# The order of the first loads and products in an eight-core attention kernel: input chunk before query-key weights, and copies moved from ScalarE to VectorE

### What is the reference?

```python
c_q = h_t @ W_DQ + b_DQ
c_kv = h_t @ W_DKV + b_DKV
q = concat([c_q @ W_UQ + b_UQ, c_q @ W_QR + b_QR])    # per head: 128 + 32
k = concat([c_kv @ W_UK + b_UK, h_t @ W_KR + b_KR])
v = c_kv @ W_UV + b_UV
attn = softmax(q k^T / sqrt(128 + 32))
x = layernorm(x + (attn v) @ W_O + b_O)
x = layernorm(x + (silu(x @ w_gate.T) * (x @ w_up.T)) @ w_down.T)
```

### What does the change do?

The first input chunk is issued first on ScalarE's queue, the query-key weights `qw` second on SyncE's. TensorE makes the latents and `keys(0)` first, then three `warm` products, then the products of the weights. The second to fourth chunks' keys are made in halves of 256 columns (`keys_part`), placed between the pieces. VectorE makes the three copies of the weight products and `q_hh` of head 0, which ScalarE made before. The first `warm` group has 7 products instead of 11, and the one in front of `rows(0)` goes; `values(0)` and `values(1)` move in front of the pieces of head 1.

```diff
-    WARM_START, WARM_ROW, WARM_NORM = 11, 1, 11
+    WARM_START, WARM_KEYS, WARM_ROW, WARM_NORM = 7, 3, 1, 11
...
             sp.dma_start(latw_sb[:, :], latw).then_inc(in_lat, 16)
-            for c in range(NC):
+            sp.dma_start(qw_sb[:, :], qw).then_inc(in_qw, 16)
+            for c in range(1, NC):
                 sp.dma_start(xT_sb[:, chunk(c)], xT[c]).then_inc(in_x[c], 16)
...
-            act.dma_start(qw_sb[:, :], qw).then_inc(in_qw, 16)
+            act.dma_start(xT_sb[:, chunk(0)], xT[0]).then_inc(in_x[0], 16)
             act.dma_start(wqr_sb[:, :, :], wqr).then_inc(in_qr, 16)
...
-            act.wait_ge(wq_ps, 1)
-            wq_out = misc[0:RB, 0:HEADS * RB].rearrange("p (h c) -> p h c", h=HEADS)
-            for r in range(2):
-                nc.scalar.copy(wq[:, :, r, 0:R], wq_out[:, :, 0:R]).then_inc(wq_ok, 1)
-            nc.scalar.copy(uw[:, :], wq_out[:, :, R]).then_inc(wq_ok, 1)
-
             act.wait_ge(cq_ps, 1)
             nc.scalar.activation(cq[:, :], ctx_ps[0:RB, 0:T], ...).then_inc(cq_ok, 1)
             keys_hi(0)
-            queries(0)
             keys_hi(1)
+            keys_f(0)
             keys_hi(2)
-            keys_f(0)
             keys_hi(3)
...
+            dve.wait_ge(wq_ps, 1)
+            wq_out = misc[0:RB, 0:HEADS * RB].rearrange("p (h c) -> p h c", h=HEADS)
+            for r in range(2):
+                nc.vector.tensor_copy(wq[:, :, r, 0:R], wq_out[:, :, 0:R]).then_inc(wq_ok, 1)
+            nc.vector.tensor_copy(uw[:, :], wq_out[:, :, R]).then_inc(wq_ok, 1)
+            dve.wait_ge(q_ps, 1)
+            nc.vector.tensor_copy(q_hh[:, head_cols(0)], query_ps(0)).then_inc(qhh_dve, 1)
             queries_lo(0)
             for n in range(HP):
                 maximum(n)
-                if n == 3:
+                if n == 5:
                     dve.wait_ge(u_ps, 1)
...
+            def keys_part(c, n):
+                pe.wait_ge(in_x[c], 16)
+                half = CH // 2
+                last = nc.tensor.matmul(bank(c)[:, n * half:(n + 1) * half], wk_sb,
+                                        xT_sb[:, c * CH + n * half:c * CH + (n + 1) * half], start=True, stop=True)
+                if n:
+                    last.then_inc(k_ps, 1)
...
+            pe.wait_ge(in_lat, 16)
+            pe.wait_ge(in_x[0], 16)
+            nc.tensor.matmul(ctx_ps[0:RB, 0:T], wdq_sb, xT_sb[:, 0:T], ...).then_inc(cq_ps, 1)
+            keys(0)
+            warm(bank(4), WARM_KEYS)
             pe.wait_ge(in_qw, 16)
             for h in range(HEADS):
                 last = nc.tensor.matmul(misc[0:RB, h * RB:(h + 1) * RB], uq_sb[:, h, :], uk_sb[:, h, :], ...)
             last.then_inc(wq_ps, 1)
-            pe.wait_ge(in_lat, 16)
-            pe.wait_ge(in_x[0], 16)
-            nc.tensor.matmul(ctx_ps[0:RB, 0:T], wdq_sb, xT_sb[:, 0:T], ...).then_inc(cq_ps, 1)
-            keys(0)
+            keys_part(1, 0)
...
             queries(0)
-            keys(1)
             piece(0)
             piece(1)
-            keys(2)
+            keys_part(1, 1)
+            keys_part(2, 0)
+            keys_part(2, 1)
             piece(2)
             piece(3)
+            keys_part(3, 0)
+            piece(4)
+            keys_part(3, 1)
+            piece(5)
             query_biases()
-            keys(3)
-            piece(4)
-            piece(5)
+            piece(6)
             pe.wait_ge(u_ok, 1)
             queries(1)
-            piece(6)
             piece(7)
             output_weights(0, range(HEADS // 2))
-            for n in pieces_at[0][:PRE[0]]:
-                piece(n)
             values(0)
             values(1)
+            for n in pieces_at[0][:PRE[0]]:
+                piece(n)
-            warm(bank(0), WARM_ROW)
             rows(0)
             values(2)
             values(3)
```

More of the change, by code:

```diff
@@ L177, in attention_ffn @@
         val_ps, vals_ok = sem("val_ps"), sem("vals_ok")
+        qhh_dve = sem("qhh_dve")
         q_ps, qhh_ok, qhi_ok, qlo_ok, qhm_ok, qhm_pool = (
@@ L301, in queries_hi @@
             def queries_hi(hd):
-                pool.wait_ge(qhh_ok, hd + 1)
+                if hd:
+                    pool.wait_ge(qhh_ok, hd)
+                else:
+                    pool.wait_ge(qhh_dve, 1)
                 nc.gpsimd.tensor_copy(q_hl[0:FEAT, head_cols(hd)], q_hh[0:FEAT, head_cols(hd)]).then_inc(qhi_ok, 1)
@@ L487, in queries_lo @@
             def queries_lo(hd):
-                dve.wait_ge(qhh_ok, queries_due(hd))
+                if hd:
+                    dve.wait_ge(qhh_ok, hd)
+                else:
+                    dve.wait_ge(qhh_dve, 1)
                 nc.vector.tensor_tensor(q_hl[FEAT:P, head_cols(hd)], query_ps(hd)[FEAT:P, :], q_hh[FEAT:P, head_cols(hd)],
@@ L705, in piece @@
                 tile = hd * TT + t
-                pe.wait_ge(qhh_ok, hd + 1)
+                if hd:
+                    pe.wait_ge(qhh_ok, hd)
+                else:
+                    pe.wait_ge(qhh_dve, 1)
                 if n > 1:
@@ L830, in project_context @@
                                          ones[SUM:SUM + 1, 0:1], start=True, stop=True).then_inc(outp_ok, 1)
+            pe.wait_ge(in_lat, 16)
+            pe.wait_ge(in_x[0], 16)
+            nc.tensor.matmul(ctx_ps[0:RB, 0:T], wdq_sb, xT_sb[:, 0:T], start=True, stop=True).then_inc(cq_ps, 1)
+            keys(0)
+            warm(bank(4), WARM_KEYS)
             pe.wait_ge(in_qw, 16)
@@ L837, in _ @@
             last.then_inc(wq_ps, 1)
-            pe.wait_ge(in_lat, 16)
-            pe.wait_ge(in_x[0], 16)
-            nc.tensor.matmul(ctx_ps[0:RB, 0:T], wdq_sb, xT_sb[:, 0:T], start=True, stop=True).then_inc(cq_ps, 1)
-            keys(0)
+            keys_part(1, 0)
             pe.wait_ge(cq_ok, 1)
```

### What does the profiler show before the change?

One profiled execution on the slowest core, in us unless ns is written; L12 is line 12 of the kernel. 1 busy time (PEld: TensorE's weight loads), 2 busy tenths in 40 slices (PEclk: granted clock), 3 DMA queues, 4 the chain that ended last, 5 costly groups with the idle time before them and its releaser, 6 DMA issues.

```text
span 107.7 us, 2320 instructions; the slowest of 8 cores (106.1 to 107.7 us)
## 1 busy us (share of the span) xinstructions
PE 99.1 (92%) x867; PEld 70.8 (66%) x867; DVE 66.2 (62%) x157; ACT 55.2 (51%) x81; POOL 73.9 (69%) x86
## 2 busy tenths in 40 slices
PE   6969999999999999999999999999999999997920
PEld 2334546865897797688688868958877859562910
DVE  5201969396978489479668947958870021955551
ACT  3225763672476387566357628535644847911400
POOL 2026359908999979969978997996999899302020
PEclk9999999999999999999999999999999999999999
DMA  2999710010000000000000000001000000000001
GB/s 46 196 275 307 270 32 6 0 31 0 0 0 6 0 0 9 0 1 0 3 4 6 0 0 0 6 0 1 0 6 0 0 0 0 6 0 0 0 3 49
DMA packets 5983, 3.41 MB, mean 32 GB/s; under 512 B 4273, under 2 KB 5011, under 8 KB 5972
## 3 DMA queue, kind: packets, MB, share of 16 engines
q1 hardware_dynamic: 5784, 2.96, 11.6%
q10 hardware_dynamic: 188, 0.30, 0.9%
HBM read 2.88 MB, written 0.13 MB: 28 GB/s over the span
## 4 chain that ended last, share of the span: by engine, by line
PE 78%; issue 7%; DMA 6%; DVE 4%; ACT 1%; POOLq 1%; POOL 1%; SPq 0%; DVEq 0%
PE mscore L714 18%; PE ctx_ps L759 17%; PE score L750 14%; PE score L751 14%; DMA xT_sb<-in_xT 6%; PE score L650 3%; PE misc L822 3%; DVE mx_part L472 2%; PE ctx_ps L672 2%; PE misc L657 2%; PE score L664 1%; ACT p_f L438 1%; PE mscore L766 1%; POOLq L79 1%; POOL rstd L360 1%
## 5 line engine op out<-in xcount | busy, mean ns | idle before, releaser
L472 DVE TENSOR_REDUCE mx_part<-mscore 128x1 f32<-128x512 f32 x64 | 41.2, 686 | 14.3 <-PE mscore L714 13.8
L341 POOL TENSOR_TENSOR p_half<-p_f 128x512 f32<-128x512 f32 x30 | 39.1, 1304 | 4.1 <-ACT p_f L438 4.1
L438 ACT ACTIVATE p_f<-score 128x1024 f32<-128x1024 f32 x32 | 32.7, 1027 | 18.0 <-PE score L751 17.6
L750 PE MATMUL score<-q_hl,k_hi 128*128 128x256 f32 x128 | 32.5, 286 | 0.3 <-ACT p_f L438 0.3
L751 PE MATMUL score<-q_hm,k_lo 65*128 65x256 f32 x128 | 32.1, 284 | 0.0
L714 PE MATMUL mscore<-k_hi,q_hh 128*128 128x512 f32 x64 | 25.5, 447 | 0.6
L750 PEld LDWEIGHTS score<-q_hl,k_hi 128*128 128x128 f32 x128 | 24.4, 191 | 1.8 <-issue 1.2
L751 PEld LDWEIGHTS score<-q_hm,k_lo 65*128 65x128 f32 x128 | 24.4, 191 | 0.8
L350 POOL TENSOR_TENSOR p_fold<-p_half 128x256 f32<-128x256 f32 x30 | 22.3, 745 | 2.3
L759 PE MATMUL ctx_ps<-p_f,vals 128*32 128x256 f32 x256 | 18.9, 382 | 0.0
L714 PEld LDWEIGHTS mscore<-k_hi,q_hh 128*128 128x128 f32 x64 | 11.4, 188 | 9.7 <-issue 8.9
(11 more groups left out here) (108 smaller groups left out, 93.1 us busy)
## 6 DMA issues: line engine op xcount, KB each, us to landing
xT_sb<-in_xT SPq DMA_DIRECT2D x4, 256.0 KB, 6.8
vw_sb<-in_vw SPq DMA_DIRECT2D x1, 708.0 KB, 8.8
wint<-in_ffw SPq DMA_DIRECT2D x1, 576.0 KB, 9.9
qw_sb<-in_qw ACTq DMA_DIRECT2D x1, 264.0 KB, 3.6
q_hm<-shift SPq DMA_DIRECT2D x14, 0.5 KB, 2.0
den<-ctx_sb SPq DMA_DIRECT2D x14, 0.5 KB, 2.0
resid<-in_x SPq DMA_DIRECT2D x1, 128.0 KB, 8.9
out<-resid SPq DMA_DIRECT2D x2, 64.0 KB, 1.6
```

What stands on the lines that cost most here:

```text
L341: nc.gpsimd.tensor_tensor(p_half[g % 4][:, :], p_f[g % NP][:, 0:2 * T], p_f[g % NP][:, 2 * T:4 * T], ALU.add).then_inc(half_ok, 1)
L438: nc.scalar.activation(p_f[g % NP][:, :], score[g % 2][:, :], ACT.Exp, scale=SCALE).then_inc(pf_ok, 1)
L472: nc.vector.reduce_max(mx_part[:, hd * TT + t, c:c + 1], bank(4 + n % 2), AX.X).then_inc(piece_max, 1)
L750: nc.tensor.matmul(o, k_hi2[:, kt], q_hl[:, head_cols(hd)], start=True, stop=False)
```

### What were the times without the change?

| what | before |
|---|---|
| time, median of 3 runs | 108.99 us (108.98 to 109.0) |
| the profiled execution, its own time | 109.46 us |
| its span on the slowest core (core 5) | 107.7 us |
| spans of the eight cores | 106.1 to 107.7 us |
| TensorE busy, share of the span | 99.1 us, 92% |
| GpSimd, VectorE, ScalarE busy | 73.9, 66.2, 55.2 us |
| chain that ended last: PE, DMA, DVE | 78%, 6%, 4% |

### What did the forecast say?

Up to the first exponential a chain, not an engine's sum, was taken as the bound. Maxima 0.25 us earlier plus a 0.32 us filler removed gave 0.57 us: 108.4 us forecast, range 107.9 to 109.1.

### Did it help?

Slower: a run takes 2.1% more time than it did.

| what | before | after |
|---|---|---|
| time, median of 4 runs each | 109.00 us (108.98 to 109.04) | 111.39 us (111.08 to 111.52) |
| ratio, 95% interval | | 1.0214 (1.0189 to 1.0239) |
| the profiled execution, its own time | 109.46 us | 111.41 us |
| its span on the slowest core | 107.7 us (core 5) | 109.6 us (core 7) |
| spans of the other seven cores | 106.1 to 107.4 us | 107.1 to 108.2 us |

The change made the kernel 2.1% slower. One core stands out: core 7 takes 109.6 us where the next takes 108.2. In the three other runs one core stood out too, each time another one (109.3, 109.7 and 109.6 us, the next ones 108.3, 108.0 and 107.8).

The account below looks back on a forecast made before the run.

Parts of the forecast that it names:

- durations of TensorE at the upper level: First products before the query product: weight products were taken at 0.70 us, as in the kernel before.
- The sum: Forecast gain over the whole kernel: 0.25 us at the first eight maxima plus 0.32 us for one filler, 0.57 us.
- the strongest way to slower: Kernel start: warm-up ends 1.7 us earlier, low clock or idling delays weight products a microsecond or more; about 110.0 us.
- the swap of the landings: First loads, nearly equal in size, trade places: chunk lands near 4.4 us, query-key weights near 7.25 us.
- a query product near 9.05 us: First query product after weights' landing, 0.14 us to start, 0.70 us products, 0.9 us copies; nothing gained there.
- 0.57 us behind the query product: Gain after the query product starts: 0.25 us by the last of eight maxima, 0.32 us from one filler.
- The first maximum: After the query product, keys ready and second chunk's product half done: it starts near 10.75 instead of 10.99 us.
- The last of the first eight maxima: End of the first eight maxima: this one, and TensorE behind it, estimated 0.25 us earlier.
- the 1.03 us gap: VectorE's idle time before the fifth maximum; half products between the pieces were to shrink it.
- The filler of 0.32 us in front of the shift rows: A warm product on the chain before the shift rows; its removal was to save 0.32 us.

### Why was the prediction wrong?

**The measured outcome.** The kernel went from 109.00 to 111.39 us; 108.4 was predicted. The main cause is the start of the first query product (`queries(0)`), which every later step follows. On the slowest core it moved from 8.96 us to 10.94; from there to the end both kernels take 98.6 to 98.7 us. What moves it is the changed front: the two loads swapped, the first products in a new order, and 7 and 3 fillers (`warm` products) in place of 11. With this front put back and everything else of the change kept, the time was 108.94 us (ratio to before 0.9993, 0.9974 to 1.0013). Within the front two parts count:

- *Clock and fillers, 1.43 us.* After seven fillers the slowest core ran its first products at the lower of TensorE's two levels (1.2 against 2.4 GHz): 2.08 us for the first chunk's keys, where another core took 1.12. With 11 fillers at the start instead of 7 the changed kernel took 110.69 us, and without the three behind the first keys also 109.96. These two steps give back 0.70 and 0.73 of the 2.39 us. The first is what is left of 1.90 us saved on products at the low level when the longer warm-up costs 1.25; the second is about what three fillers take at the upper level (0.74 us). Taking four fillers from the kernel before, and nothing else, cost 3.3%.
- *Order, about 1.0%.* What stayed at 109.96 us is the new order. The weight products come last, and the query product needs VectorE's copies of them (0.82 us), which then have only a half product of the second chunk to hide behind: the query product starts 1.03 us after the weight products end. With the front put back, the latents and the first keys run while the copies are made. That the front holds this part is shown by putting it back. That it is the place of the copies is read from one of the slowest cores of either kernel, on which no product waits for a transfer; the copies alone were not moved.

**The step that failed: durations of TensorE at the upper level.** The sum took the first products at the speed they had in the kernel before (0.70 us for the weight products), and left the low clock to a separate sentence on the strongest way to slower. That sentence named the mechanism rightly: the shorter warm-up ends 1.7 us earlier, the first products and three fillers run at the low clock, and the weight products start a microsecond or more late. They started 1.45 us later on the slowest core than on a core at the upper level (8.86 against 7.41), and took 1.12 us instead of 0.71, which the sentence did not count. It was priced at 110.0 us and given a chance of 0.13; 111.39 us came. The trace of the kernel before showed already that its 11 fillers last 3.85 to 4.87 us from core to core. At 4.87 us all eleven run at the pace of the first seven (3.17 us), so one core was still at the low level when the eleventh ended; cutting four put real products there: seven of the eight cores ran the latents in 0.88 to 1.06 us instead of 0.59. And the metric is the slowest of eight cores: one core at the low level is enough.

The Trainium skill, "TensorE: Matmul & The Clock Gate", section "What's actually happening", says that the number of products at the low rate changes from run to run of one kernel. The spans agree: another core stood out in each of the four executions. Within one of them the trace shows the same from core to core: seven fillers left core 7 at the low level for the first keys (2.08 us) and core 1 not (1.12). The same section of the Trainium skill puts the price of the ramp at under 1% of a typical kernel's span. Here the measurement decides: 3.3% for four fillers in the kernel before.

**Half right: the swap of the landings.** The chunk was expected near 4.4 us and landed at 4.48. The weights were expected near 7.25 us, as the last thing that the query product waits for. They landed at 5.6 us on the slowest core and at 7.4 on core 1, whose weight products waited for them 0.28 us. There the forecast of a query product near 9.05 us (its terms, 7.25 + 0.14 + 0.70 + 0.9, make 8.99) held: 9.07. On core 5 the half product in front waited 0.56 us for the second chunk. On the other six TensorE's own sequence set the start: latents, keys, three fillers, weight products, then the wait for the copies. With 11 fillers and none behind the keys, three cores started it at 9.58 or 9.59 us (a fourth at 9.48) with no wait for a transfer. The 8.96 us that 9.05 was compared with was also the latest of eight cores, in an execution 0.46 us above the median; the median core started at 7.9 us before and at 8.9 after, so a start near 9 us was a loss for most cores.

**Wrong in size: 0.57 us behind the query product.** The first maximum was expected 1.70 us behind the start of the query product, where it was 2.03 before, and came 1.71 behind it. The last of the first eight maxima was expected 0.25 us earlier. Counted from the start of the query product it ended 17.31 - 8.96 = 8.35 us later before and 19.48 - 10.94 = 8.54 after: 0.19 later. The half products in front of the third piece, the bias products in front of the seventh and the next head's query product in front of the eighth left VectorE waiting 0.72, 0.34 and 0.36 us, together more than the 1.03 us gap of before. The filler of 0.32 us in front of the shift rows did go. Net, span minus the start of the query product shrank from 98.7 to 98.6 us on a core: about 0.1 us, not 0.57.

### What carries over to other kernels?

A filler product in front of a wait is not free to drop because the wait is longer: it can also decide at which level the real products behind the wait run (four fillers cost 3.3% here), and on eight cores the unluckiest one sets the time. When two loads are swapped, compare what follows each of them up to their join: the one with the longer tail of copies should not come last. A gain that is read from one core's trace should be counted from the event where the cores' paths meet again; here span minus the start of the first query product told in one number that the rest of the change was worth 0.1 us. That number is to be trusted only where TensorE is back at the upper level by then: in the kernel before with seven fillers three cores took 100.3 to 100.7 us from there, not 98.7.

### What did the runs show of the hardware?

The granted clock in the profile did not show the two levels. On core 7 after the change (stretch in us, its length, PE busy, granted clock, DMA share, GB/s):

```profile
5.60:7.60 2.00, 2.00 (x4) 1.00 0.88 236
8.90:9.90 1.00, 1.00 (x17) 1.00 1.03 306
```

It reads 1.00 while the keys' products took 2.08 us and the weight products 1.12, against 1.12 and 0.71 on core 1. The level has to be read from durations of equal instructions.

How long the low level lasts did not follow from idle time. Core 7 idled 0.38 us between the last filler and the latents, and its products ran at the low level to the end of the weight products; from 9.90 us the half keys take 0.70 us as on core 1. Core 1 idled 0.60 us in the same place and was at the upper level at 4.83 us. Core 0 of the same execution did not idle there, and its latents (1.06 us) and part of its first keys (1.59 us) still ran at the low level.

Nor did work without a break end it at once. In the kernel before with seven fillers, core 3 idled 1.19 us behind them; its TensorE was then busy without a break from 5.41 us on, and the products were at the low level until about 13.4 us: the second chunk's keys took 2.07 us and the first two pieces 1.84, against 1.13 and 1.04 on core 5 of the kernel before.

With 11 fillers and no idle time in front of the latents, no core of the two runs with the changed order took more than 1.21 us for the first keys. Which core is hit changes from run to run; what decides it was not tried.
